# Router logits of a mixture phase: weights stationary, tokens streaming, then turned back

**Profile.** How to read it: one execution, slowest core, us unless ns; L and a number is a source line. 1 busy time by engine, 2 the same in 40 slices (tenths; PEclk the granted TensorE clock), 3 DMA queues, 4 the chain that set the end, 5 groups by cost and what they waited for, 6 DMA issues and landing times. The chain is left out here.

```text
span 1906.0 us, 29265 instructions
## 1 busy us (share of the span) xinstructions
PE 1670.2 (88%) x9846; PEld 1080.2 (57%) x9846; DVE 1299.0 (68%) x2445; ACT 917.1 (48%) x2021; POOL 459.1 (24%) x714
## 2 busy tenths in 40 slices
PE   6899999995997889999999379899879958868997
PEld 5344444444886777656666264344458836648886
DVE  4899999957665673566655468899764425655676
ACT  2477878764542342223333246677643346733221
POOL 1210000004140121772222352000041363441001
PEclk9799999997998898999999697999989979985999
DMA  6231111111000009342121234322100049931000
GB/s 204 54 99 40 34 34 42 34 37 50 1 1 9 1 34 356 125 53 79 62 64 46 90 128 103 94 59 59 64 26 1 1 54 93 91 36 65 12 15 20
DMA packets 141374, 117.65 MB, mean 62 GB/s; under 512 B 90458, under 2 KB 111978, under 8 KB 139308
## 3 DMA queue, kind: packets, MB, share of 16 engines
q1 hardware_dynamic: 130284, 94.25, 19.9%
q0 software_dynamic: 10944, 21.54, 4.7%
HBM read 74.44 MB, written 41.29 MB: 61 GB/s over the span
## 5 line engine op out<-in xcount | busy, mean ns | idle before, releaser
L632 DVE TENSOR_REDUCE l_MX_s<-l0a_SM 128x2 f32<-128x1024 f32 x256 | 303.6, 1221 | 20.0 <-PE l0a_SM L621 19.6
L698 ACT ACTIVATE l0a_PT<-l0a_ST 128x512 f32<-128x512 f32 x512 | 271.7, 603 | 91.2 <-PE l0a_ST L690 91.1
L698 ACT ACTIVATE l2a_PT<-l2a_ST 128x512 f32<-128x512 f32 x256 | 137.6, 600 | 64.1 <-PE l2a_ST L690 63.2
L632 DVE TENSOR_REDUCE l2x_MX_s<-l2a_SM 128x2 f32<-128x1024 f32 x128 | 150.7, 1220 | 22.6 <-PE l2a_SM L621 22.5
L690 PE MATMUL l0a_ST<-l_QA_s,l_KA_s 50*128 50x512 f32 x512 | 145.6, 431 | 0.6 <-ACT l0a_PT L698 0.6
L1428 PE MATMUL l1e_UG<-l1e_wall_s,l1e_XTb_s 128*128 x312 | 140.5, 593 | 0.5 <-ACT l1e_XTb_s L1513 0.5
L711 PE MATMUL l0a_PV<-l0a_PT,l_VA_s 128*32 128x512 f32 x1024 | 138.0, 610 | 3.0 <-ACT l0a_PT L698 0.4
L621 PE MATMUL l0a_SM<-l_KA_s,l_QA_s 48*128 48x512 f32 x512 | 135.6, 492 | 5.3 <-DVE l_MX_s L632 4.5
L1521 DVE TENSOR_TENSOR l1e_H_s<-l1e_SU_s,l1e_UG 128x512 f32<-128x512 f32 x55 | 37.8, 687 | 125.1 <-PE l1e_UG L1428 125.1
L690 PEld LDWEIGHTS l0a_ST<-l_QA_s,l_KA_s 50*128 50x128 f32 x512 | 70.1, 189 | 75.6 <-ACT l0a_PT L698 40.2
L621 PEld LDWEIGHTS l0a_SM<-l_KA_s,l_QA_s 48*128 48x128 f32 x512 | 52.9, 191 | 91.7 <-issue 53.9
(11 more groups left out here) (497 smaller groups left out, 4322.5 us busy)
## 6 DMA issues: line engine op xcount, KB each, us to landing
l1e_wall_s<-l_w SPq DMA_DIRECT2D x8, 1536.0 KB, 18.9
l_QA_s<-l_Qs SPq DMA_DIRECT2D x64, 96.0 KB, 2.3
l_KA_s<-l_Ks SPq DMA_DIRECT2D x128, 48.0 KB
l2x_QA_s<-l_Qs SPq DMA_DIRECT2D x192, 32.0 KB, 1.8
l_gathered<-l1e_zero_s SPq DMA_DIRECT2D x1, 4992.0 KB, 17.3
l1e_Xg_s<-l_gathered SPq DMA_DIRECT2D x39, 128.0 KB, 2.1
l_O_s<-l_results SPq DMA_DIRECT2D x16, 256.0 KB, 3.3
l2x_KA_s<-l_Ks SPq DMA_DIRECT2D x64, 64.0 KB, 1.9
```

The costliest lines, as they stand in the source:

```text
L632: e.tensor_reduce(to, SM[:, number["max", u, i] % 2], AXX, ALU.max).then_inc(mx_done, 1)
L698: e.activation(PT[:, (u * NS + s) % 4, a, :], ST[:, n % 3, :], ACT.Exp).then_inc(exp_done, 1)
```

**Old kernel.**

| what | us |
|---|---|
| median of three runs | 1906.2 (1904.95 to 1908.39) |
| the profiled execution, own time | 1907.21 |
| its span, first to last instruction | 1906.0 |
| TensorE busy, whole kernel | 1670.2 (88% of the span) |
| VectorE busy | 1299.0 (68%) |
| ScalarE busy | 917.1 (48%) |
| mean granted TensorE clock | 0.928 of full speed |
| phase `l3w`: first logits matmul starts | 1715.45 |
| phase `l3w`: last VectorE instruction starts | 1748.07 |
| phase `l3f`: first matmul starts | 1752.46 |

**Task.**

```python
# last layer's mixture, T = 2048 tokens, H = 256, E = 128, K = 8, TOPK = 4
xt = x.reshape(T, H)
probs = softmax(xt @ w_router, axis=-1)
topk_p, topk_idx = top_k(probs, TOPK)
topk_w = topk_p / (sum(topk_p, axis=-1, keepdims=True) + EPS)
...
p = amplitudes[..., 0] ** 2 + amplitudes[..., 1] ** 2
mix = p / (sum(p, axis=-1, keepdims=True) + EPS)
mix_sel = mix[topk_idx]
mixed = einsum('tek,tki->tei', mix_sel, basis)
...
coeff = topk_w * expert_scale[topk_idx]
out = einsum('teh,te->th', down, coeff)
```

**Change tried.** For each batch of 512 tokens, six matmuls hold the router weights stationary and stream 512 token columns, which gives the logits with experts on the partitions (`LT`). ScalarE copies them to SBUF (`LF`), and TensorE transposes each tile of 128 tokens back into `LG`, which now has three PSUM buffers. Two batches are computed before the first tile, the third and fourth behind the last tile of the first and second batch. All that comes after `LG` is as it was.

```diff
--- before.py
+++ after.py
@@ -2206,12 +2206,16 @@
         s1 = ph.sb("s1", [P, 3])
         mix = ph.sb("mix", [P, K])
         CT = ph.sb("CT", [P, 2, P])
-        LG = ph.ps("logits", [P, 4, 512])
+        LF = ph.sb("LF", [P, 2, S])
+        LT = ph.ps("columns", [P, 2, S])
+        LG = ph.ps("logits", [P, 3, 512])
         TP = ph.ps("TP", [P, 2, 512])
         CP = ph.ps("CP", [P, NT, K])
         consts_in = ph.sem("consts_in")
         fill = ph.sem("fill")
         dv = ph.sem("dv")
+        lt_ready = ph.sem("lt_ready")
+        lf_done = ph.sem("lf_done")
         lg_ready = ph.sem("lg_ready")
         mx_done = ph.sem("mx_done")
         neg_done = ph.sem("neg_done")
@@ -2235,16 +2239,26 @@
             @block.tensor
             def _(e):
                 e.wait_ge(w_ready, n_split)
+                def columns(b):
+                    need(e, lf_done, b - 1)
+                    for k in range(KD):
+                        for j, (wi, xi) in enumerate(HI_LO):
+                            mm = e.matmul(LT[:, b % 2, :], wv[wi][:, k, :], core.XT[xi][:, k, b * S:(b + 1) * S],
+                                          start=(k == 0 and j == 0), stop=(k == KD - 1 and j == 2))
+                    mm.then_inc(lt_ready, 1)
+
+                columns(0)
+                columns(1)
                 for i in range(NT + 6):
                     if i < NT:
-                        need(e, mx_done, i - 3)
-                        need(e, ex_done, i - 3)
-                        for k in range(KD):
-                            for j, (xi, wi) in enumerate(HI_LO):
-                                mm = e.matmul(LG[:, i % 4, 0:n_exp], core.XT[xi][:, k, i * P:(i + 1) * P],
-                                              wv[wi][:, k, :], start=(k == 0 and j == 0),
-                                              stop=(k == KD - 1 and j == 2))
-                        mm.then_inc(lg_ready, 1)
+                        b, r = divmod(i, TPB)
+                        if r == 0:
+                            e.wait_ge(lf_done, b + 1)
+                        need(e, mx_done, i - 2)
+                        need(e, ex_done, i - 2)
+                        e.transpose(LG[:, i % 3, 0:n_exp], LF[:, b % 2, r * P:(r + 1) * P], core.ident[:]).then_inc(lg_ready, 1)
+                        if r == TPB - 1 and b + 2 < B:
+                            columns(b + 2)
                     t = i - 5
                     if 0 <= t < NT:
                         e.wait_ge(comb_done, t + 1)
@@ -2259,11 +2273,20 @@
 
             @block.scalar
             def _(e):
+                def feature_rows(b):
+                    e.wait_ge(lt_ready, b + 1)
+                    need(e, lg_ready, TPB * (b - 1))
+                    e.activation(LF[:, b % 2], LT[:, b % 2], ACT.Copy).then_inc(lf_done, 1)
+
                 act_split()
+                feature_rows(0)
+                feature_rows(1)
                 for i in range(NT + 5):
+                    if i >= TPB and i % TPB == 0 and i // TPB + 1 < B:
+                        feature_rows(i // TPB + 1)
                     if i < NT:
                         e.wait_ge(neg_done, i + 1)
-                        e.activation(ex[:, i, 0:n_exp], LG[:, i % 4, 0:n_exp], ACT.Exp, bias=neg[:, i:i + 1],
+                        e.activation(ex[:, i, 0:n_exp], LG[:, i % 3, 0:n_exp], ACT.Exp, bias=neg[:, i:i + 1],
                                      accum_out=total[:, i:i + 1]).then_inc(ex_done, 1)
                     t = i - 5
                     if 0 <= t < NT:
@@ -2299,7 +2322,7 @@
                 for i in range(NT + 3):
                     if i < NT:
                         e.wait_ge(lg_ready, i + 1)
-                        e.tensor_reduce(mx[:, i:i + 1], LG[:, i % 4, 0:n_exp], AXX, ALU.max).then_inc(mx_done, 1)
+                        e.tensor_reduce(mx[:, i:i + 1], LG[:, i % 3, 0:n_exp], AXX, ALU.max).then_inc(mx_done, 1)
                     t = i - 2
                     if 0 <= t < NT:
                         e.wait_ge(ex_done, t + 1)
```

**After the run.** Run time stayed within half a per cent, down by 0.33%.

The kernel after takes 1901.51 us, the median of 8 runs (1898.25 to 1903.81). The kernel before, run beside it, takes 1908.22 us, the median of 8 (1904.95 to 1912.22). The ratio is 0.9967, with a 95% interval of 0.9954 to 0.9981, so between 3.6 and 8.8 us of 1908 are gone, 6.3 at the ratio itself.

The account below looks back on a forecast made before the run. The prediction took TensorE at the 0.50 clock to bound the router phase. From 1906.2 us it subtracted 6.9 for less TensorE work and added 1.0 for fill and bubbles, giving 1900.3 us, range 1897.0 to 1903.6.

Parts of the forecast that it names:

- TensorE held the phase up: Router's weights phase before: TensorE sets the pace, busy all 21 us between 1722 and 1743, 1.83 us a tile at 0.50.
- A batch of six wide matmuls: Router phase after: six 512-column matmuls should cost about 2.55 us, 0.64 us a tile; two batches precede the first logits.
- The phase gains 6.9 us even at the lower clock: Router phase: TensorE needs 1.40 us a tile, 0.43 us less, which over 16 tiles is 6.9 us.
- fill and bubbles: Router phase: loss from two batches first, three logits buffers and four ScalarE copies, estimated at 1 to 2 us.
- the dense start raises the clock: Router phase: if the first two batches raise the clock, VectorE's 0.96 us a tile bounds it; gain up to 8 us.
- The gain of the phase reaches the end: From router phase into the next: the chain runs through both, so the whole gain should reach the kernel's end.
- The way to a slower kernel: Router phase: queues held up some 2 us at each of four borders, next clock rise 2 us later; 1909.3 us, slower 0.03.
- the sum: Whole kernel: 1906.2 - 6.9 + 1.0 = about 1900.3 us.

**Why the prediction was right.**

The kernel became faster by 6.3 us (ratio 0.9967, 0.9954 to 0.9981). The main cause is that TensorE, which held up the router phase, streams 24 matmuls of 512 columns in place of 96 of 128: the phase shrinks from 32.62 to 25.64 us. With the same stationary weights, copies and transposes but streams of 128 columns the phase took 39.24 us, so it is the width that does it. It does it in two nearly equal parts. Less time per tile at the same clock of 0.50 gives 21.93 - 17.96 = 3.97 us over the 15 tiles, less 0.31 us for the later first reduce, 3.7 us. The clock, which rose to 1.00 behind wide streams and stayed at 0.50 wherever all matmuls of this phase were narrow, gives 17.96 - 14.64 = 3.3 us. The 17.96 us are what the 15 tiles from the first to the last reduce would take at 0.50, put together from two runs: 10.50 us for the first eight from the kernel after with its first two batches in 128 columns, 7.46 us for the last seven from the one with all batches in 128 columns.

- TensorE held the phase up, 1.83 us a tile at a clock of 0.50. Right: from the eighth tile on the reduces of before are 1.83 us apart, with VectorE waiting about 0.9 us before each; it waits 9.1 us in all. After, its waits for logits are 2.4 us.
- A batch of six wide matmuls costs about 2.55 us at 0.50, and two batches stand ahead of the first logits. Right: the wide matmuls start 0.43 us apart, and the first transpose back starts at 5.3 us. The clock rose only at 6.0 us, behind the two batches and not within them.
- The phase gains 6.9 us even at the lower clock, from 1.40 us of TensorE work per tile, less 1 us for fill and bubbles, so 5.9 us. This step was wrong in size: at 0.50 it is 3.7 us. If the 6.9 us of work are kept, the fill and bubbles are 3.2 us and not 1. A sum of TensorE's work leaves out that its queue is in order. With the first two batches narrow, the clock at 0.50 and the last two batches wide, VectorE waited 1.82 and 2.04 us at the two batch borders, and the first eight tiles, with both borders in them, took 10.50 us, more than the 9.10 us of before. The gain at that clock comes only from the last seven tiles, 7.46 us in place of 12.83, when all batches are done.
- If the dense start raises the clock, VectorE becomes the bound at 0.96 us a tile. Right in kind: the clock was at 0.99 from 1725.2 to 1735 us, and VectorE was busy for 8.21 of 9.80 us. Its turn is shorter than it was read, 0.87 us from reduce to reduce where it doesn't wait, but two waits at batch borders (0.56 and 0.85 us) and the fall of the clock at about 1735.6 bring the mean to 0.98 us. The gain with the risen clock, put at up to 8 us, is 7.0 us.
- The gain of the phase reaches the end. Right: the next phase starts 4.39 us behind this one before and after, and takes 153.5 and 153.1 us.
- The way to a slower kernel, batches and copies holding up the queues at each of four borders by 2 us, is real at the lower clock, but at two borders only: that is the 1.82 and 2.04 us. At the higher one they cost 0.56 and 0.85 us.

So the time was met partly by luck: at the lower clock the gain falls 2.2 us short of the 5.9 us in the sum, and the rise of the clock, which the sum left out as an extra, brought 3.3 us. That the clock is worth microseconds here is shown by the kernel before with useless matmuls ahead of its first logits: with 12 wide ones, 5.1 us of them, its phase took 32.28 us, and with as much useless work in narrow ones 36.35 us.

What stays open is the exact split between work and clock: no run had wide batches and the lower clock from end to end, since the clock rose sooner or later in each run that streamed them. Each phase is also read from one execution, and how far the moment of the rise moves between executions of the same kernel is not shown.

**What to carry to other kernels.**

Where a stage is held up by TensorE at the lower clock, wide streams can pay twice, by their lower cost per column and by the clock that they bring along, so look for the clock in the windows of that stage before and behind the change. A sum of an engine's work is a bound, not a forecast, where bulk work stands in an in-order queue ahead of what feeds the next engine: spreading the batches over the tiles, with one batch ahead, took the phase from 25.64 to 24.33 us, in one execution of each. Compare phases from their own first instruction when what comes ahead spreads by more than the effect.

**What the runs showed of the hardware.**

A matmul of 512 columns (two fp32r operands, each with its own weight load) starts 0.427 us after the one before at a clock of 0.50, but one of 128 columns 0.213 us, half of that and not a quarter. At 1.00 two of 128 are 0.11 us apart. The Trainium skill, in "TensorE: Matmul & The Clock Gate", section "Wait — 56ns, not 53.3ns?", gives 426.7 and 106.7 ns from start to start of back-to-back matmuls of the two widths at the lower clock: the trace agrees for 512 columns, and for 128 it shows twice as much. The Trainium skill, on the same page "TensorE: Matmul & The Clock Gate", section "LDWEIGHTS (loading the stationary operand)", has a weight load take its number of columns divided by 1.2 in ns, by which a load of 128 columns is an estimate of 107 ns. By these figures of the Trainium skill's page "TensorE: Matmul & The Clock Gate", load plus stream is an estimate of 107 + 107 = 214 ns, near the 213 at 0.50. But that sum is no rule: for 512 columns it would be 107 + 427 = 534 ns where the trace has 427, and at 1.00 the whole pair of 128 columns takes 0.11 us. What holds the narrow pairs at twice their stream at 0.50 stays open.

The clock stayed at 0.50 through 21 us in which TensorE was busy with narrow matmuls without a gap, those of the logits 0.213 us apart. The width alone does not decide: in the attention ahead of the router phase, in the trace of before, 64 matmuls of 128 columns with only 32 columns of stationary operand started about 0.05 us apart from 1573.3 us on, behind six of 256 columns, and the clock rose among them, at about 1575.8. In the router phase it rose 6.0 us after the first matmul in after, 6.2 us with 12 useless wide ones ahead, and 9.5 us where the wide ones were spread. It fell again while TensorE was still at work: in after at about 1735.6, with the last wide matmul at 1731.9 and only transposes and small products since, and in the before with useless wide matmuls at 1726.8, 8 us after the last wide one.
